# Causal attention with fp32 side pieces only behind mixes and maximum searches behind scores

## The edit

Only `arranged()` changes, and so the order of the program; every engine does the same instructions as before. Behind a mix there may now stand an M, one of D or O, and up to two rotation or V pieces, and still up to two searches that have come due. Behind scores there stand only searches, up to three in a row, and they may be taken up to 12 us (of the model's time) before they are due.

```diff
+    SEARCHES = 3
+    EARLY = 12.0
...
                 main = starts[min(g, TOTAL)]
-                if later and later[0][0] <= g and banks[0] <= now:
+                if atom == "A" and searches and searches[0][0][0] == "M" and searches[0][1] <= main:
+                    if finds[-1] + 0.4 <= now and banks[0] <= now:
+                        put(searches.popleft()[0])
+                if atom == "A" and later and later[0][0] <= g and banks[0] <= now:
                     piece = later.popleft()[1]
                     put(piece)
                     if piece[0] == "D":
                         later.append((g + 4, ("O", piece[1])))
-                elif rotations and rotations[0][1] <= main and banks[0] <= now:
+                for _ in range(2 if atom == "A" else 0):
+                    if not rotations or rotations[0][1] > main or banks[0] > now:
+                        break
                     piece = rotations[0][0]
-                    if piece[0][0] != "Q" or piece[1] < SLOTS or g >= first[piece[1] - SLOTS + 1] - LAG:
-                        put(rotations.popleft()[0])
-                for _ in range(2):
-                    if not searches or searches[0][1] > main:
+                    if piece[0][0] == "Q" and piece[1] >= SLOTS and g < first[piece[1] - SLOTS + 1] - LAG:
                         break
-                    piece = searches[0][0]
-                    if moved.get(piece[1], 1e9) > now or (finds if piece[0] == "X" else banks)[0] > now:
+                    put(rotations.popleft()[0])
+                for _ in range(SEARCHES if atom == "S" else 2):
+                    if not searches or searches[0][0][0] != "X":
                         break
-                    if piece[0] == "M" and finds[-1] + 0.4 > now:
+                    if searches[0][1] > main + (EARLY if atom == "S" else 0.0):
+                        break
+                    if moved.get(searches[0][0][1], 1e9) > now or finds[0] > now:
                         break
                     put(searches.popleft()[0])
```

## The program it belongs to

```python
q = (x @ wq.T + bq).reshape(Bx, Sx, H, DK).transpose(0, 2, 1, 3)
k = (x @ wk.T + bk).reshape(Bx, Sx, H, DK).transpose(0, 2, 1, 3)
v = (x @ wv.T + bv).reshape(Bx, Sx, H, DV).transpose(0, 2, 1, 3)
q, k = _rope(q, k)
scores = jnp.einsum('bhqd,bhkd->bhqk', q, k)
causal = jnp.triu(jnp.ones((Sx, Sx), dtype=bool), k=1)
scores = jnp.where(causal[None, None], -jnp.inf, scores)
attn = jax.nn.softmax(scores / math.sqrt(DK), axis=-1)
out = jnp.einsum('bhqk,bhkd->bhqd', attn, v)
out = out.transpose(0, 2, 1, 3).reshape(Bx, Sx, H * DV)
return out @ wo.T + bo
```

## Where the time went without the edit

| | |
|---|---|
| time, median of 3 | 2888.38 us (2879.62 to 2888.62) |
| the profiled execution | 2886.83 us, span 2884.7 us |
| mean granted TensorE clock | 0.926 |
| PE busy over the span | 2529.3 us (88%) |
| DVE, ACT, POOL busy | 1811.5, 1896.6, 1777.0 us |
| causal attention | from about 1700 to 2860 us of the span |

### Profiler output for the unedited kernel

How to read it: one execution, slowest core, us unless ns; L and a number is a source line. 1 busy time by engine, 2 the same in 40 slices (tenths; PEclk the granted TensorE clock), 3 DMA queues, 4 the chain that set the end, 5 groups by cost and what they waited for, 6 DMA issues and landing times. The chain is left out here.

```text
span 2884.7 us, 29004 instructions
## 1 busy us (share of the span) xinstructions
PE 2529.3 (88%) x10104; PEld 1201.0 (42%) x10104; DVE 1811.5 (63%) x2559; ACT 1896.6 (66%) x1277; POOL 1777.0 (62%) x807
## 2 busy tenths in 40 slices
PE   4789899989899999999897476789999999999997
PEld 2333343434343433333332253345545444544454
DVE  6667676767776777767574474556555655555552
ACT  0699999999999999999999231233333333333343
POOL 0277777777777777777777322254646564655664
PEclk8899999999999999999998676899999999999998
DMA  4212121121221311212010012322122222212210
GB/s 135 57 46 70 36 71 45 40 79 36 52 70 37 86 34 40 79 36 66 25 23 0 8 36 64 71 45 62 34 62 50 56 50 45 51 45 48 53 23 19
DMA packets 87315, 143.02 MB, mean 50 GB/s; under 512 B 15219, under 2 KB 20851, under 8 KB 87171
## 3 DMA queue, kind: packets, MB, share of 16 engines
q1 hardware_dynamic: 87170, 141.17, 20.4%
HBM read 37.68 MB, written 27.28 MB: 23 GB/s over the span
## 5 line engine op out<-in xcount | busy, mean ns | idle before, releaser
L498 POOL TENSOR_TENSOR da_sums<-da_sums,da_weights 128x1024 f32<-128x1024 f32 x448 | 1069.3, 2387 | 171.2 <-ACT da_weights L473 134.2
L578 DVE TENSOR_SCALAR da_weights<-da_scores 128x1024 f32<-128x1024 f32 x512 | 624.6, 1220 | 371.3 <-PE da_scores L419 369.5
L1505 ACT ACTIVATE ca_weights<-ca_scores 128x512 f32<-128x512 f32 (+3 forms) x640 | 310.0, 532 | 645.7 <-PE ca_scores L1463 360.2
L434 PE MATMUL da_mixed<-da_weights,da_values 128*64 128x512 f32 x2048 | 592.6, 661 | 145.6 <-ACT da_weights L473 145.4
L1609 POOL TENSOR_TENSOR ca_sums<-ca_sums,ca_weights 128x1024 f32<-128x1024 f32 (+3 forms) x264 | 520.5, 1972 | 300.6 <-ACT ca_weights L1505 295.3
L418 PE MATMUL da_scores<-da_q_high,da_k_both 128*128 128x512 f32 x1024 | 516.1, 504 | 10.3 <-DMA da_q_low<-da_aux 6.0
L463 ACT ACTIVATE da_weights<-da_weights 128x4096 f32<-128x4096 f32 x128 | 456.3, 3614 | 100.9 <-DVE da_weights L578 100.6
L1660 DVE TENSOR_REDUCE ca_maxima<-ca_found 128x1 f32<-128x512 f32 (+3 forms) x640 | 368.5, 606 | 186.3 <-PE ca_found L1386 115.7
L471 ACT ACTIVATE da_weights<-da_weights,da_eps 128x4096 f32<-128x4096 f32 (+1 forms) x96 | 464.8, 4842 | 0.4
L473 ACT ACTIVATE da_weights<-da_weights 128x4096 f32<-128x4096 f32 (+1 forms) x96 | 457.0, 4761 | 9.1 <-ACT da_weights L471 0.4
L419 PE MATMUL da_scores<-da_q_low,da_k_both 128*128 128x512 f32 x1024 | 416.7, 407 | 0.0
(11 more groups left out here) (165 smaller groups left out, 2491.9 us busy)
## 6 DMA issues: line engine op xcount, KB each, us to landing
k_store<-da_top SPq DMA_DIRECT2D x128, 128.0 KB
da_k_both<-k_store SPq DMA_DIRECT2D x32, 512.0 KB
da_q_high<-da_top SPq DMA_DIRECT2D x128, 128.0 KB
ca_k_both<-ca_top SPq DMA_DIRECT2D x128, 128.0 KB, 2.3
ca_q_high<-ca_top SPq DMA_DIRECT2D x128, 128.0 KB, 2.3
k_store<-da_rest SPq DMA_DIRECT2D x64, 128.0 KB
da_q_low<-da_rest SPq DMA_DIRECT2D x64, 128.0 KB
ca_k_both<-ca_rest SPq DMA_DIRECT2D x64, 128.0 KB, 2.3
```

Of the source, the lines that this page charges most:

```text
L434: last = pe.matmul(mixed[rows, t % 2, :], values[:, p % 2, c, rows], weights[:, u % RING, half * QB:(half + 1) * QB], start=c == 0, stop=c ...
L498: pool.tensor_tensor(total, total, weights[:, u % RING, :], ALU.add).then_inc(summed, 1)
L578: dve.tensor_scalar(weights[:, g % RING, :], scores[:, g % 2, :], -2.0, 0.0, ALU.mult, ALU.max).then_inc(clipped, 1)
L1505: act.activation(weights[:, g % RING, h, c0:QB], scores[:, k % BANKS, c0:QB], ACT.Exp, scale=SCALE).then_inc(weighed, 1)
```

## Measured

The kernel now needs 1.2% less time.

The changed kernel takes 2850.82 us, the median of four runs (2850.03 to 2852.25); beside it the kernel before took 2888.5 us. The ratio is 0.988, with a 95% interval from 0.9865 to 0.9895: 37.7 us less. The profiled execution has a span of 2850.3 us, 34.4 us shorter than that of before.

A forecast was written before the change was run, and what follows sets the result against it. The prediction took TensorE's own time to bound causal attention: 2888 us less 12 for matmul order and 10 for shorter idle waits gives 2866 us, range 2835 to 2895.

The forecast's parts named there:

- TensorE alone sets the time: Causal attention, 200 us of its middle: TensorE busy 189 us, VectorE, ScalarE, GpSimd 111, 73, 113; only TensorE's time counts.
- Order gives back 12 us: TensorE's matmul order: 100 side pieces moved from scores to behind mixes save changes of matmul kind, 0.1 us each, about 12 us.
- Waits give back 10 us: Rotation pieces' 31 us of waits for low parts and scaled outputs: coming a mix later takes a third, about 10 us.
- The clock: TensorE's granted clock, 0.97 in mid-attention: no term in the sum; falling behind gaps only in the slower case near 2908 us.
- Searches taken early cost nothing: Searches behind scores: coming up to 12 us earlier costs nothing as long as VectorE has room, which it has.
- The feared bunching: Side pieces in bunches of two to four meet occupied banks: 0.6 us more idle per step, near 2908 us; slower, chance 0.19.

## Afterwards

### Why the prediction was right, but for the weights of its steps

The main cause of the measured 37.7 us (1.2% of 2888.5 us) is that TensorE waits less for side banks (the three PSUM banks that all side pieces share), and that it no longer falls to its lower clock in the middle of the stage, around such waits. In the 21 steps that hold the gain, the same matmuls take 649.3 us in place of 682.0: idle time falls from 34.0 to 17.7 us, the waits of side pieces in it from 32.4 to 15.0 us. Busy time falls from 648.0 to 631.6 us, while the time at 1.2 GHz falls from 30.7 us to none.

Three runs tell timing from the order of fp32 and fp32r matmuls. With the searches merely put ahead of the side pieces in the same slot, which takes away all 86 changes of form that the change takes away, the kernel before became only 3.8 us faster. With every side piece from behind scores put behind the next mix, at the same count of changes, it became 17.8 us faster. With the old places kept and the side banks reckoned as held 2 us longer it became 22.1 us faster, with ten more changes of form. Cheaper changes are a small part, 3.8 us by the first of these runs; priced by a run that put 258 changes into the changed kernel and lost 21 us, 86 of them would be 7 us.

- "TensorE alone sets the time" held. VectorE, ScalarE and GpSimd are busy for 390.0, 251.2 and 374.4 us of the 649.3 us after, and no gain came from them.
- "Order gives back 12 us" was mis-sized; this is the step that failed. It supposed 100 pieces behind scores, each splitting scores from searches, at 0.1 us. The program has 70 there, 43 of them with a search behind, and a change of form cost 0.04 us by the run that took 86 of them away and 0.08 us by the run that put 258 in, waits and clock included in both. The 0.1 us was the difference of two distances from a mix to the next start, 1.01 us for a rotation piece and 0.91 us for a denominator piece. Mix and both pieces are plain fp32, so it holds no change between fp32 and fp32r at all; and a rotation piece behind a mix has the same 1.01 us in the changed kernel. The step is worth at most 4 to 7 us.
- "Waits give back 10 us" (a third of 31 us, as a piece comes a mix later) had the right mechanism and was too small. Coming a mix later shortened the same wait in step 18 from 2.71 to 1.71 us, as forecast. The two kinds of wait that it went by fell from 31.3 to 17.8 us, by 13.5; and other side pieces waited too, so that all idle time of TensorE in the 21 steps fell by 16.3 us.
- The clock was left out of the sum and named only as what might go wrong. It is the missing term: around waits of before (2.62; 1.61 and 1.59; 2.71 and 1.97; 2.62; 1.59 and 1.29 us) the trace has the five stretches at 1.2 GHz, up to 13.8 us of busy time. The longest wait of the changed kernel there is 1.71 us, and it has no such stretch. The Trainium skill, "TensorE: Matmul & The Clock Gate", section "A second HAM failure mode: psum-queue depth-cycling", tells of a kernel that "micro-idles between MM groups" while it goes round its PSUM banks, so that the clock swings between its two levels. This trace agrees: the 21 steps before the change have 34.0 us of idle time in gaps of at most 2.71 us, and 30.7 us at the lower level.
- "Searches taken early cost nothing" held, and they bring nothing: without both rules for searches the kernel took 2852.4 us.
- The feared bunching came without its cost. Slots with two or more side pieces are there, 67 in place of 18, but they did not meet more held banks: the waits of side pieces fell from 32.4 to 15.0 us in these steps.

So the errors offset each other in part: most of the 12 us of order were not there, and some 6 us more idle time and up to 14 us of clock were not counted. That the number came as near as 15 us is partly luck: without the 12 us for order the same reasoning gives 2878 us, 27 us above the measured 2851.

What stays open: of the 37.7 us, moving each piece to the next mix gave 17.8 us, and the rest came only when the whole stream was placed under the new rule. That the rest is better spacing is read from the idle time (25.1 us against 17.7 us) but was not isolated by a run. Between these two kernels, with the same number of changes of form, TensorE's busy time differs by another 6.0 us, of which 3.4 us at the lower clock explain at most 1.7. The clock was not held fixed in any run, so its share has only the upper bound, and it comes from one profiled execution of each kernel: with the order alone changed, the time at 1.2 GHz was 13.7 us in place of 30.7 though the waits of side pieces fell only from 32.4 to 29.2 us.

### What to carry to other kernels

When one in-order engine is busy for 95% of a stage, look at which of its waits are long and at what the granted clock does around them, before counting the cost of switching between kinds of work: here 34 us of idle time stood beside up to 14 us that the lower clock cost. Put a piece that may find its buffer still held behind the longest independent work of that engine, not right behind the work that starts the chain which frees the buffer; here that was behind the mix and not behind the scores. And if a placement comes from a cost model, compare its hold times with the trace: the bank of a denominator piece was held for some 8 us after its matmul where it was looked at (step 18), against 4.5 us in the model, and raising the model's table by 2 us gave 22 us.

### What the runs showed of the hardware

- The granted clock fell to 1.2 GHz in the middle of a busy stage around waits of only 1.3 to 2.7 us, and one such stretch lasted 13.7 us, in which a wait of 1.97 us came. A wait of 1.89 us began 5.5 us after its end and brought no further one. A kernel whose longest wait there was 1.71 us kept the full clock for 649 us.
- The length of a single wait does not tell whether the clock falls. In the kernel before, a wait of 2.09 us was followed by no stretch at 1.2 GHz; in the changed kernel with shorter holds, one of 2.43 us by none, but one of 1.72 us by 3.4 us at 1.2 GHz.
- Going between plain fp32 and fp32r matmuls cost 0.04 us each time by one run and 0.08 us by another, with what waits and clock changed in them included.
